# Row maxima of the attention scores stored and loaded on ScalarE's transfer queue

### What is the reference?

```python
xn = _layernorm(x, axis=-1)
x = x + attn(xn, Wq, Wk, Wv, Wo) + ffn(xn, w_router, corr_bias, gate_w, up_w, down_w, sh_gate_w, sh_up_w, sh_down_w)
# attn, q and k after the rotary embedding:
scores = einsum('bhqd,bhkd->bhqk', q, k) / sqrt(HEAD_DIM)
scores = where(causal, scores, -inf)
attn = softmax(scores, axis=-1)
out = einsum('bhqk,bhkd->bhqd', attn, v)
return out.transpose(0, 2, 1, 3).reshape(B, S, 256) @ Wo.T
```

### What does the change do?

`max_rows` leaves SyncE's program. ScalarE gets its two halves: `max_out(g + 1)`, the store, behind exponential u = 6 of group g, and `max_in(g + 1)`, the load, behind u = 9, the last of the group. SyncE issues its q/k loads of batch 1 without the stores and loads of the maxima between them.

```diff
-            def max_rows(g):
-
-                sp.wait_ge(m_part3, g + 1)
-                sp.dma_start(max_dram[g].rearrange("a h (c t) -> (h c) a t", t=P), negm[:]).then_inc(m_out, 16)
-                sp.wait_ge(m_out, 16 * (g + 1))
-                h0 = G * (g % GPB)
-                sp.dma_start(qs[(g // GPB) % BUFS][ROWS:ROWS + 3, h0:h0 + G], max_dram[g]).then_inc(m_in[g % 2], 16)
-
...
-            for g in range(LEAD):
-                max_rows(g)
+            for g in range(KD):
                 load_qk(1, g)
...
-                if k - 2 + LEAD < NG:
-                    max_rows(k - 2 + LEAD)
-
...
+            def max_out(g):
+
+                act.wait_ge(m_part3, g + 1)
+                act.dma_start(max_dram[g].rearrange("a h (c t) -> (h c) a t", t=P), negm[:]).then_inc(m_out, 16)
+
+            def max_in(g):
+
+                act.wait_ge(m_out, 16 * (g + 1))
+                h0 = G * (g % GPB)
+                if g % (GPB // 2) == 0:
+                    act.wait_ge(qk_in[g // GPB][g % GPB // 2], 16 * 2 * len(QPART))
+                act.dma_start(qs[(g // GPB) % BUFS][ROWS:ROWS + 3, h0:h0 + G], max_dram[g]).then_inc(m_in[g % 2], 16)
+
...
             for g in range(LEAD - 1):
                 part1(g)
+                max_out(g)
+                max_in(g)
             for g in range(NG + 3):
                 b, r = g // GPB, g % GPB
                 for u in range(NS):
                     if g < NG:
                         exp_unit(g, u)
+                    if u == 6 and g - 1 + LEAD < NG:
+                        max_out(g - 1 + LEAD)
+                    if u == 9 and g - 1 + LEAD < NG:
+                        max_in(g - 1 + LEAD)
```

### What does the profiler show before the change?

The page is one execution under the profiler, slowest core; times in us unless marked ns, Lnnn a source line. Parts: engine busy times, 40 slices in busy tenths (PEclk is TensorE's granted clock), DMA queues, the critical chain, the costliest instruction groups (busy, mean ns, idle before and its releaser), DMA issues. The chain is left out here.

```text
span 785.1 us, 15198 instructions
## 1 busy us (share of the span) xinstructions
PE 675.5 (86%) x3845; PEld 460.6 (59%) x3846; DVE 447.5 (57%) x1028; ACT 283.1 (36%) x611; POOL 357.5 (46%) x545
## 2 busy tenths in 40 slices
PE   4998887864999999999999999966686865879985
PEld 4743565542777777777777776733343533445553
DVE  5599677761444444444444444457576746649951
ACT  2333455554222222222222222213353423425652
POOL 1043699993444444444444434335333506233530
PEclk9999999995999999999999999977788988789999
DMA  6573588882555333333333323339956929572320
GB/s 228 166 153 83 186 240 254 253 253 81 148 156 155 116 100 107 102 105 105 102 103 104 106 94 96 97 108 145 168 84 124 149 70 178 65 163 65 96 77 27
DMA packets 87972, 102.37 MB, mean 130 GB/s; under 512 B 10895, under 2 KB 77423, under 8 KB 87935
## 3 DMA queue, kind: packets, MB, share of 16 engines
q1 hardware_dynamic: 75058, 70.60, 36.0%
q0 software_dynamic: 10704, 29.24, 14.8%
q10 hardware_dynamic: 2176, 2.10, 0.8%
HBM read 70.33 MB, written 31.52 MB: 130 GB/s over the span
## 5 line engine op out<-in xcount | busy, mean ns | idle before, releaser
L852 POOL DMA_INDIRECT xg<-xn_dram,token x127 | 123.6, 973 | 162.7 <-PE bank L867 159.9
L874 PE MATMUL bank<-w_gu,exT 128*128 x508 | 174.5, 467 | 0.0
L1307 DVE TENSOR_REDUCE mx<-bank 128x1 f32<-128x512 f32 (+3 forms) x176 | 108.7, 635 | 72.7 <-PE bank L1136 70.7
L890 PE MATMUL bank<-w_dn,ehT 88*128 x508 | 130.9, 379 | 1.1 <-ACT ehT L923 1.1
L948 DVE TENSOR_TENSOR eh<-bank,esilu 128x176 f32<-128x176 f32 x127 | 43.4, 342 | 142.4 <-ACT esilu L928 142.4
L1254 ACT ACTIVATE pt<-bank 128x512 f32<-128x512 f32 x128 | 76.3, 598 | 120.0 <-PE bank L1157 116.3
L890 PEld LDWEIGHTS bank<-w_dn,ehT 88*128 88x128 f32 x508 | 96.3, 190 | 34.8 <-issue 1.5
L1107 POOL DMA_INDIRECT gath<-slots_y_dram,cidx x96 | 91.7, 955 | 37.4 <-issue 24.4
L874 PEld LDWEIGHTS bank<-w_gu,exT 128*128 128x128 f32 x508 | 89.1, 196 | 27.4 <-issue 1.0
L928 ACT ACTIVATE esilu<-bank 128x176 f32<-128x176 f32 x127 | 40.3, 317 | 134.8 <-PE bank L874 134.8
L923 ACT ACTIVATE ehT<-bank 88x256 f32<-88x256 f32 x127 | 48.2, 379 | 102.4 <-PE bank L883 102.4
(11 more groups left out here) (149 smaller groups left out, 1007.2 us busy)
## 6 DMA issues: line engine op xcount, KB each, us to landing
slots_y_dram<-ey SPq DMA_DIRECT2D x127, 128.0 KB, 1.7
qk_parts_dram<-front SPq DMA_DIRECT2D x24, 256.0 KB, 2.7
front<-qk_parts_dram SPq DMA_DIRECT2D x48, 128.0 KB, 3.6
w_dn<-in_down_w_dram SPq DMA_DIRECT2D x4, 1408.0 KB
w_gu<-in_gate_w_dram SPq DMA_DIRECT2D x16, 352.0 KB, 3.9
w_gu<-in_up_w_dram SPq DMA_DIRECT2D x16, 352.0 KB, 4.3
q_second<-qk_parts_dram SPq DMA_DIRECT2D x24, 128.0 KB, 7.4
k_second<-qk_parts_dram SPq DMA_DIRECT2D x24, 128.0 KB, 8.1
```

Of the source, the lines that this page charges most:

```text
L852: pool.indirect_dma_start(out=xg[:, b, :], out_offset=None, in_=shared.xn_dram, in_offset=bass.IndirectOffsetOnAxis(ap=token[:, b:b + 1], ...
L874: mm = pe.matmul(psGU[b][:, 0:2 * M].rearrange("p (g m) -> p g m", g=2), xT[:, b, k, :], w_gu[:, :, bass.ds(e, 1), k, :].rearrange("p g e ...
L890: mm = pe.matmul(psY[b][:, 0:D], hT[:, b, k, :], w_dn[:, bass.ds(e, 1), k, :].rearrange("p e n -> p (e n)"), start=(k == 0), stop=(k == 1))
L1307: dve.tensor_reduce(mx[:, g % 2, h0:h0 + len(heads), c], bS[n % 3][:, 0:w * len(heads)].rearrange("p (h k) -> p h k", k=w), AX.X, ALU.max) ...
```

### How fast was the old version?

| | |
|---|---|
| time, median of 3 runs | 789.74 us (789.0 to 790.58) |
| span of the profiled execution | 785.1 us |
| TensorE matmul busy | 675.5 us (86%) |
| VectorE busy | 447.5 us (57%) |
| ScalarE busy | 283.1 us (36%) |
| chain that ended last, DMA | 10%, of it the store of the maxima 8% |

### Faster or slower?

New time over old: 1.018, so slower.

The changed kernel takes 802.34 us (median of 4 runs, 800.98 to 803.72), against 789.37 us before (median of 4): a ratio of 1.018, 95% interval 1.0145 to 1.0224, so some 13 us slower. The profiled execution has a span of 799.2 us, 14.1 us more than before; 1.8 us of that had built up before the attention block, whose first score matmul started at 519.97 us before and at 521.81 us after.

The account below looks back on a forecast made before the run. The prediction took the attention stage to decide, with TensorE idle 42.8 us awaiting row maxima. Removing 43 us of waits and 7 us of low-clock matmuls and adding 26 us gave 790 - 43 - 7 + 26 = 766 us, range 752 to 781.

Parts of the forecast that it names:

- What bounds the kernel: Attention stage, last 250 us: TensorE bounds it where nothing is late, but six groups begin idle awaiting row maxima, 42.8 us.
- waiting in order within one queue, so that another queue passes the bulk: SyncE's queue: the 12 KB maxima store landed after 13.6 us behind q/k loads; another queue was to avoid that wait.
- Removed: nearly all of the 42.8 us: TensorE's idle time ahead of six attention groups, awaiting row maxima, was to go almost entirely; 43 us in the sum.
- 6 x 3: Six or so groups whose maxima transfers meet the bulk on the shared DMA engines: 3 us each still to pay.
- ScalarE issues the load only after its exponential u = 9 ... so 1.4 us: Maxima load issued at group end holds TensorE 1.4 us; charged to six groups, within the 26 us added.
- Perhaps 7 us of matmuls at the lower clock: TensorE matmuls after each stall run at the lower clock; an estimated 7 us was to be removed with the stalls.
- The way to the other side: Bulk delays the store on any queue: 42.8 us stay, late load adds some 12, about 800 us; chance of slower 0.07.

### Why the prediction failed

**The main cause.** The change was meant to let the small store of the row maxima pass the q/k loads by way of another queue. It didn't pass them: a store issued on ScalarE's queue behind twelve q/k loads of SyncE took 10.7 us to land where a store with nothing ahead took 1.4 us, and its first packet ran only after 1507 of the loads' 1536 packets. TensorE's long waits therefore stayed, 49.3 us after against 42.8 us before, and the load of the maxima, now issued at the end of a group, added eight short waits of 5.3 us. That is 11.8 us more idle time, of 14.1 us more span in the profiled executions (1.8 us of it from ahead of the attention block) and 13 us in the timed ones.

**What bounds the kernel: right.** The prediction put the loss into TensorE idling ahead of the exp matmuls (the second score matmuls of a group, which need the row maxima), and the cause of that into the q/k loads. With the q/k loads of batches 2 and 3 cut to an eighth, the kernel before took 751.7 us instead of 789.4, and four of its six long waits were gone.

**The step that failed: "waiting in order within one queue, so that another queue passes the bulk", and with it "Removed: nearly all of the 42.8 us".** The observation was right, that the 12 KB store landed when SyncE's loads were through; that this was a property of one queue was not in the trace, which had no small transfer on ScalarE's queue during a burst. It did have two signs against it that went unused. An output store on ScalarE's queue, issued at 626.71 us while SyncE's loads were still moving, took 6.4 us to land, where the median was 2.5. And GpSimd's gathers, on a third queue, were late in every burst. From issue to landing in the kernel before, first those issued between 582 and 590 us, beside a burst, and then those of a calm group, between 714 and 723 us:

```profile
DMA to landing us min/median/max: 9.5/10.1/11.3
```

```profile
DMA to landing us min/median/max: 2.7/2.8/3.6
```

Three runs speak of it. With the store and load on GpSimd's queue the kernel took 805.6 us and the waits were 56.9 us; there they also stood behind the gathers. With the q/k loads moved to GpSimd's queue and the store on ScalarE's, that queue still moved no packet for 4 us, until the loads had let up. And with the q/k loads left on SyncE's queue but only three under way at a time, the changed kernel took 773.9 us, 28.4 us less, and the waits fell by 28.9 us. What holds the store up is how much of the loads has been issued ahead of it, not the queue that it is on. This is no exact rule: in the first burst, of 24 loads, the store began with 487 packets issued before it still to move.

The term "6 x 3", what sharing the DMA engines with the bulk would still cost the six that meet it, fell with the same step: the five long waits were 4.4 to 13.9 us.

The Trainium skill says, in "DMA: Bandwidth & Descriptors", section "Issuing engines are not separate DMA queues", that transfers issued by different engines run on the same sixteen DMA engines, and that issuing from several saves only the time to initiate them. The trace agrees with both halves: the store gained no free way, and it did gain an earlier issue, at 531.2 us on ScalarE against 544.2 us on SyncE with the same order of loads. The section "Queues, rings and completion order" of the Trainium skill's same page has each DMA engine take turns, packet by packet, between the queues that it has work for. The trace shows no such turns for what was issued behind the loads: nothing of the store moved in 8 us, while SyncE's queue moved 794 packets, and the gathers issued during the burst took up to 12.8 us to land. Either the engines took no turns, or the store had not reached them; the runs don't tell which, and what a second queue is worth here goes by the measurement.

**The moved order of the q/k loads: missed.** The prediction said nothing of when the loads would be issued once SyncE no longer waited for the maxima. Both halves of batch 1 are now issued in one row, 15 of the 24 loads ahead of the first store, and TensorE stood 13.9 us ahead of group 0, where before it stood 7.9 and 6.8 us ahead of groups 1 and 2. Later bursts begin at the end of a group and not behind the store and load of the next maxima (604.5 us against 608.2 us for the same one), so each catches the store of one group earlier: the long waits stand ahead of groups 3, 5, 7 and 9 and not 4, 6, 8 and 10. They grew from 28.1 to 35.3 us, though the transfers did not: in the chains of waits the four stores and loads took 52.4 us together before and 52.6 us after. What shrank is TensorE's work between the issue of the store and the wait, 24.6 us in the four before and 17.5 us after. Ahead of groups 6 and 10 it had the output projection of the batch before to do (8.1 and 8.0 us in all, against 4.2 to 4.4 us at every other one). By the runs with and without most of these loads they cost 42.9 us after against 37.7 us before, so 5.2 us of the 13. With this order alone, everything on SyncE's queue as before, the kernel took 796.3 us, slower by 7 us; there SyncE itself was held for 8.1 us at the issue of one load.

**"ScalarE issues the load only after its exponential u = 9 ... so 1.4 us": right in kind, too large a term.** The short waits were 0.3 to 1.3 us, 5.3 us in all, in place of 26 us with those that were to meet the bulk. With most of the q/k loads cut away they were 0.3 to 1.6 us and 7.6 us in all, and the changed kernel was still slower by 7.7 us: the position costs what the short waits show.

**"Perhaps 7 us of matmuls at the lower clock": not earned here.** The first exp matmul behind each of the five long waits took 0.61 us, as before, against 0.39 us behind the short ones, and the mean granted clock of the profiled execution was 0.927, against 0.939 before. Where the waits were cut with most of the loads, the profiled execution's mean granted clock rose from 0.927 to 0.955.

**The way to the other side.** The prediction named it: the bulk delays the store whatever its queue, and the time is about 800 us. The measured 802.3 us is near it, and its core is what happened: another queue gave no way past. The closeness of the number is in part luck. It had the 42.8 us stay and the late load add 12 us; measured, the late load added 5.3 us, and the long waits grew by 6.5 us through the order of the loads, of which it has nothing. That the DMA engines themselves are the place of the delay is not shown. Its chance of 0.07 was too small for something that the trace before spoke for. Where in the path the store waits, at the making of its descriptors, at the DMA engines or at the 16 partitions that each q/k load writes, the runs leave open.

### What carries over to other kernels?

Here a small transfer that others wait for was freed by bounding what is issued ahead of it, not by another queue: with three 128 KB loads under way instead of twelve, the store took 5.1 us instead of 10.7 and 28 us came back. Before moving a wait off one engine, look what that wait also held back there; here it had spaced the q/k loads between the stores. And when a trace shows a transfer landing late, it shows a backlog, not whose backlog; look for transfers of the other queues in the same stretch (here the gathers, 10.1 us against 2.8) before giving it a price.

### What did the runs show of the hardware?

- A 12 KB store (48 packets of 256 bytes) on ScalarE's queue moved no packet for 8 us while SyncE's queue moved 794 packets and GpSimd's 110, of gathers issued before the store, and then all of them within 2 us. With the loads on GpSimd's queue it stood still for 4 us too.
- Gathers on GpSimd's queue, issued while SyncE's burst of q/k loads was under way, took 9.5 to 11.3 us to land in the kernel before, against 2.7 to 3.6 us in a calm group.
- The twelve q/k loads, 1.5 MB in 1 KB rows to 16 partitions each, keep the DMA engines busy throughout (a share of 1.00 from 571 to 593 us), yet together with the gathers only 113 packets a microsecond were moved (905 in 8 us); a burst of twelve takes about 16 to 20 us from its first issue to its last landing.
- An engine that issues transfers can be held at the issue: one load took SyncE 7.1 us in the changed kernel and 8.1 us with the order of loads moved alone, each time the 20th of the 24 q/k loads, with 1528 and 1641 packets of SyncE's loads issued and not yet begun, against 0.43 us as a rule.
